# Attention runs of a graph network: address loads, window columns, and the turns of the third run at other places in the batch

**Trace summary.** One profiled execution on the slowest core, in us unless ns is written; L12 is line 12 of the kernel. 1 busy time (PEld: TensorE's weight loads), 2 busy tenths in 40 slices (PEclk: granted clock), 3 DMA queues, 4 the chain that ended last, 5 costly groups with the idle time before them and its releaser, 6 DMA issues. The chain is left out here.

```text
span 6716.4 us, 125109 instructions
## 1 busy us (share of the span) xinstructions
PE 4940.8 (74%) x17468; PEld 3007.0 (45%) x17468; DVE 4433.3 (66%) x12371; ACT 2607.8 (39%) x10329; POOL 4466.0 (66%) x4723
## 2 busy tenths in 40 slices
PE   9977777766666567777767777776877787666666
PEld 4445545434444344444434444444444444333333
DVE  5146656556666768787768887777666676655555
ACT  3310000000000057777757777766666666000000
POOL 0057777777777547777757777757666663677776
PEclk9988888877777778888878888886677676877777
DMA  6544444455555455555535555535444453444443
GB/s 207 153 137 122 123 122 122 117 151 166 169 166 165 141 161 159 158 159 154 159 106 148 152 153 148 152 97 144 131 133 132 130 141 88 135 116 116 116 115 107
DMA packets 505110, 935.58 MB, mean 139 GB/s; under 512 B 142585, under 2 KB 324114, under 8 KB 504185
## 3 DMA queue, kind: packets, MB, share of 16 engines
q0 software_dynamic: 220816, 608.37, 32.7%
q1 hardware_dynamic: 232144, 232.88, 11.5%
q10 hardware_dynamic: 51354, 86.34, 3.9%
HBM read 785.08 MB, written 142.07 MB: 138 GB/s over the span
## 5 line engine op out<-in xcount | busy, mean ns | idle before, releaser
L1905 POOL DMA_INDIRECT rows_a<-table,rows_tile x2310 | 2220.9, 961 | 968.6 <-issue 441.0
L919 PE MATMUL ps<-rows_a,hot_a 128*128 x4980 | 1774.3, 489 | 738.5 <-DMA rows_a<-table,rows_tile 219.8
L2266 ACT ACTIVATE weighed_a<-rows_a,ex_a 128x64 f32 x8532 | 2071.4, 336 | 173.1 <-issue 136.1
L2351 PE MATMUL ps<-weighed_a,hot_a 128*128 128x260 f32 x4980 | 2003.9, 520 | 81.7 <-ACT weighed_a L2266 61.7
L762 POOL DMA_INDIRECT rows_a<-table,rows_tile x1489 | 1413.3, 949 | 476.1 <-issue 295.6
L919 PEld LDWEIGHTS ps<-rows_a,hot_a 128*128 128x128 f32 x4980 | 1055.2, 237 | 1380.1 <-DVE agg L833 672.3
L833 DVE TENSOR_TENSOR agg<-agg,ps 128x256 f32 (+1 forms) x2490 | 1042.6, 419 | 925.8 <-PE ps L919 829.5
L2160 DVE TENSOR_TENSOR agg<-agg,ps 128x260 f32 x2490 | 1035.4, 416 | 351.7 <-PE ps L2351 229.2
L2351 PEld LDWEIGHTS ps<-weighed_a,hot_a 128*128 128x128 f32 x4980 | 1030.9, 241 | 344.2 <-issue 196.0
L762 POOL DMA_INDIRECT rows_a<-table,row x759 | 721.6, 951 | 231.9 <-issue 156.5
L2454 ACT ACTIVATE root_a<-mv_a,eps 128x1 f32<-128x1 f32 x49 | 14.4, 294 | 947.3 <-DVE mv_a L2483 726.0
(11 more groups left out here) (364 smaller groups left out, 4401.1 us busy)
## 6 DMA issues: line engine op xcount, KB each, us to landing
rows_a<-table SPq DMA_DIRECT2D x6528, 1.0 KB
hott_a<-hott_dram SPq DMA_DIRECT2D x156, 512.0 KB
rows_a<-table SPq DMA_DIRECT2D x4608, 1.0 KB
rows_a<-table,rows_tile POOLq DMA_INDIRECT x3799
table<-ob SPq DMA_DIRECT2D x48, 1024.0 KB, 4.4
rows_a<-table ACTq DMA_DIRECT2D x2304, 1.0 KB
hott_piece<-dloc_dram ACTq DMA_DIRECT2D x49, 544.0 KB
hott_dram<-hott_piece ACTq DMA_DIRECT2D x49, 544.0 KB
```

The lines of the kernel that those rows point to most:

```text
L919: nc.tensor.matmul(ps[n % banks][:, 0:width], hot[:, m % nbuf, j, :], mine[n % 4], start=True, stop=True).then_inc(step_done, 1)
L1905: nc.gpsimd.indirect_dma_start(out=rows[:, t % GRING, :], out_offset=None, in_=table, in_offset=bass.IndirectOffsetOnAxis(ap=index[:, t:t ...
L2266: ins = nc.scalar.mul(step_heads(weighed[:, s, :])[:, h, 0:DH], steps[s % 4][h], ex[:, k % GV, s, h:h + 1])
L2351: nc.tensor.matmul(ps[j % banks][:, 0:W4], hot[:, j, :], weighed[:, j, :], start=True, stop=True).then_inc(step_done, 1)
```

**Old kernel.**

| what | value |
|---|---|
| median of 3 runs | 6723.27 us (6719.29 to 6725.75) |
| profiled execution, its own time | 6718.15 us |
| its span | 6716.4 us |
| TensorE busy | 4940.8 us, 74% |
| VectorE busy | 4433.3 us, 66% |
| ScalarE busy | 2607.8 us, 39% |
| GpSimd busy | 4466.0 us, 66% |

**Reference program.**

```python
def _gat_layer(h, W, al, ar, src, dst, residual):
    N = h.shape[0]
    H, D = al.shape
    feat = (h @ W).reshape(N, H, D)
    el = jnp.sum(feat * al[None], axis=-1)
    er = jnp.sum(feat * ar[None], axis=-1)
    e = jax.nn.leaky_relu(el[src] + er[dst], NEG_SLOPE)
    m = jax.ops.segment_max(e, dst, num_segments=N)
    ...
    ex = jnp.exp(e - m[dst])
    den = jax.ops.segment_sum(ex, dst, num_segments=N)
    a = ex / jnp.maximum(den[dst], jnp.asarray(1e-09, ex.dtype))
    msg = a[:, :, None] * feat[src]
    out = jax.ops.segment_sum(msg, dst, num_segments=N)
    if residual:
        out = out + h.reshape(N, H, D)
    out = jax.nn.relu(out)
    return out.reshape(N, H * D)
h = _gat_layer(x, W0, al0, ar0, src, dst, residual=True)
h = _gat_layer(h, W1, al1, ar1, src, dst, residual=True)
h = _gat_layer(h, W2, al2, ar2, src, dst, residual=False)
```

**Patch.** In each attention batch VectorE loads the addresses of the next four block sums ahead of an addition and no longer behind it. The window of the next batch is filled and framed before VectorE's first weighing; TensorE turns it behind sum 2 and not 3, VectorE copies the turned window ahead of the long one-hot comparison, and the product of the logit columns comes ahead of sum 5 and not 6. In the third run the inversion of the root moves from step 0 to 6, the normalising from 1 to 9, TensorE's turn from 4 to 11 and its product from 12 to 15, and the normalised block is stored one batch later. The shares of weighing stay as they were. Beside that, the doubled keys are compared on VectorE at the end of the first attention table, not on GpSimd at its start, and stored after block 46, not 20; the transposed one-hots are made in 47 pieces of 18 steps, not 49 of 17.

```diff
 BY_DVE = (5, 12)
-HOTT = -(-S // NB)
+HOTT = 18
+PIECES = -(-S // HOTT)
...
             @block.gpsimd
             def _(pool):
                 nc.gpsimd.memset(er_all[:, NB:NBA, :], 0.0).then_inc(cleared, 1)
-                pool.wait_ge(keys_in, 16)
-                nc.gpsimd.tensor_scalar(twice[:], twice[:], iota_p[0:UG * H], None, ALU.is_equal).then_inc(twice_made, 1)
...
+                dve.wait_ge(keys_in, 16)
+                nc.vector.tensor_scalar(twice[:], twice[:], iota_p[0:UG * H], None, ALU.is_equal).then_inc(twice_made, 1)
...
-                    if i == 20:
+                    if i == NB - 3:
...
-            if at == 0 and before is not None and before % LAG == LAG - 1:
+            if at == 6 and before is not None and before % LAG == LAG - 1:
                 self.invert(dve, before // LAG)
...
-            if at == 1 and i >= LAG:
+            if at == 9 and i >= LAG:
                 self.normalise(dve, i - LAG)
...
-            if at == 4:
+            if at == 11:
                 if j:
                     pe.wait_ge(self.taken, j)
                 self.turn(pe, j, slot_bank)
-            elif at == 12:
+            elif at == 15:
                 self.times(pe, j, slot_bank)
...
-            normed, asked, taken = (BATCH_OF.get(k - q) for q in (KEPT_BEHIND, ASKED_BEHIND, BEHIND))
+            normed, asked, taken = (BATCH_OF.get(k - q) for q in (BEHIND, ASKED_BEHIND, BEHIND))
...
                     rescale(k, acc[0])
                     accumulate(k, 0, acc[0])
-                    weigh(k, BY_DVE[0])
-                    accumulate(k, 1, acc[1])
                     if n:
                         at = window(n)
                         fill(n)
                         frame(n, at)
+                    if BY_DVE:
+                        weigh(k, BY_DVE[0])
+                    accumulate(k, 1, acc[1])
                     accumulate(k, 2, acc[2])
+                    if n:
+                        copy_window(n)
                     if k != KG - 2:
                         one_hots(k, 1)
+                    rest_of = accs(k, 1)
                     accumulate(k, 3, acc[3])
-                    if n:
-                        copy_window(n)
-                    acc = accs(k, 1)
+                    acc = rest_of
                     accumulate(k, 4, acc[0])
                     if n:
                         within_rows(n)
+                    rest_of = accs(k, 2)
                     accumulate(k, 5, acc[1])
...
                     if n and n != KG - 1:
                         one_hots(n, 0)
+                    rest_of = accs(k, 3)
                     accumulate(k, 10, acc[2])
...
                     sums(k, 0, 1)
                     if n:
                         er_of_edges(n, 0, er_rows(n, 0))
-                    sums(k, 1, 3)
+                    sums(k, 1, 2)
                     if n:
                         er_of_edges(n, 1, er_rows(n, 1))
-                    sums(k, 3, 4)
+                    sums(k, 2, 3)
                     if n:
                         turn_window(n)
-                    sums(k, 4, 5)
+                    sums(k, 3, 5)
+                    if n:
+                        el_of_edges(n)
+                    sums(k, 5, 6)
                     if n:
                         er_of_edges(n, 2, er_rows(n, 2))
-                    sums(k, 5, 6)
-                    if n:
-                        el_of_edges(n)
```

More of the change, by code:

```diff
@@ L80 @@
 BY_DVE = (5, 12)
-HOTT = -(-S // NB)
+HOTT = 18
+PIECES = -(-S // HOTT)
+assert PIECES < NB and PIECES * HOTT <= SP_
 def by_pool(k):
@@ L209, in build @@
     key_dram = nc.dram_tensor("key_dram", (1, S * H), FP, kind="Internal").ap()
-    hott_dram = nc.dram_tensor("hott_dram", (P, NB * HOTT * P), BF, kind="Internal").ap()
+    hott_dram = nc.dram_tensor("hott_dram", (P, PIECES * HOTT * P), BF, kind="Internal").ap()
     twice_dram = nc.dram_tensor("twice_dram", (UG * H, S * H), FP, kind="Internal").ap()
@@ L1177, in act_end @@
         def act_end(self, act, i):
+            if i >= PIECES:
+                return
             act.wait_ge(self.piece_made, i + 1)
@@ L1180, in act_end @@
             act.wait_ge(self.piece_out, 16 * (i + 1))
-            if i + 1 < NB:
+            if i + 1 < PIECES:
                 self.load_piece(act, i + 1)
@@ L1207, in dve @@
                 nc.vector.tensor_scalar(a, a, self.inv[:, 1:2], None, ALU.mult).then_inc(self.unit, 1)
-            elif at == 9:
+            elif at == 9 and i < PIECES:
                 dve.wait_ge(self.piece_in, 16 * (i + 1))
@@ L1757, in sp @@
         def sp(self, sp, k):
-            normed, asked, taken = (BATCH_OF.get(k - q) for q in (KEPT_BEHIND, ASKED_BEHIND, BEHIND))
-            if normed is not None and normed >= LAG and k - KEPT_BEHIND < KG:
+            normed, asked, taken = (BATCH_OF.get(k - q) for q in (BEHIND, ASKED_BEHIND, BEHIND))
+            if normed is not None and normed >= LAG and k - BEHIND < KG:
                 self.keep(sp, normed - LAG)
@@ L2207, in _ @@
                     accumulate(k, 7, acc[3])
-                    weigh(k, BY_DVE[1])
-                    acc = accs(k, 2)
+                    if BY_DVE:
+                        weigh(k, BY_DVE[-1])
+                    acc = rest_of
                     accumulate(k, 8, acc[0])
@@ L2220, in _ @@
                     accumulate(k, 11, acc[3])
-                    acc = accs(k, 3)
+                    acc = rest_of
                     accumulate(k, 12, acc[0])
```

**After the run.** Faster: a run takes 2.7% less time than it did.

The changed kernel takes 6541.99 us (median of 4 runs, 6534.17 to 6547.07); beside it the kernel before took 6721.28 us. The ratio is 0.9734, with a 95% interval from 0.9717 to 0.9751: 179 us faster. The forecast was 6570 us, with a range from 6490 to 6655.

The account below looks back on a forecast made before the run. Each attention batch was taken as a loop of TensorE, VectorE and ScalarE with no engine saturated. 6723 - 108 - 15 - 45 gave about 6555, set at 6570 us since such sums seldom arrive whole; 8 in 10 between 6490 and 6655.

Parts of the forecast that it names:

- the third run's own places: Third attention run: removing TensorE's stand at sum four and VectorE's wait for the root saves 108 us, returning clock 15 us.
- TensorE's stand for the bank: Third run, ahead of the turn at sum four: TensorE waits for ScalarE's late copy, 1.4 us a batch over 49 batches.
- VectorE's wait for the root: Third run, head of every fourth batch: VectorE waits 30.3 us over the window, 0.8 us a batch over 49 batches.
- The clock: Third run: some of TensorE's granted clock, 0.71 against 0.88, comes back once the pauses are gone; estimated at 15 us.
- The column product one sum earlier, the loads included: All three runs: VectorE's wait for the window's column product shrinks, 0.3 us on each of 156 batches, 45 us.
- At sum eleven the bank is long free: Third run: with the turn moved to sum eleven, TensorE no longer waits for the bank ScalarE's copy frees.
- The prediction's way to slower: Window copy ahead of the long comparison makes VectorE wait 1.1 us in 156 batches, 172 us; end at 6835 us; slower 0.04.
- The comparison moved from GpSimd and the fewer pieces: Doubled-key comparison moved off GpSimd and two fewer pieces: counted as nothing.

**Why the time fell, and where the prediction was right and wrong.**

The main cause is one stand of TensorE in the third attention run. The turn of the normalised block at sum four needed a PSUM bank that ScalarE emptied only behind its seventh weighing. With nothing changed but that copy, issued behind the second weighing, the third run fell from 1168.9 to 1066.0 us and the kernel from 6720.1 to 6619.5 us. The second part are VectorE's address loads: with them alone put back, the changed kernel took 6601.7 us and not 6542.0, and its third run 1063.1 us and not 1003.8. These two, 103 and 59 us, make up nearly all of the 165 us by which the third run got shorter. The second is had only with the first: with the third run's pieces put back where they were, and the early loads and columns kept, the third run took 1147.2 us, 22 less than before.

- **The total.** The forecast of 6570 us was 28 us too high, and the range held the time. Faster was right. But the terms behind it did not come as they were put, and that the total came so near is in part luck: the third run's own places gave 107 us where 123 had been put on them, the parts shared by all three runs 58 us in the third and 5.5 in the others where 45 had been put, and these misses nearly cancel.
- **TensorE's stand for the bank: right in kind, too small in size.** The prediction priced it by its recorded wait, 1.4 us in each of 49 batches, 69 us. With the bank freed early and nothing else changed, the third run fell by 103 us. The step that failed is the price: a stand was counted by its own length. In the timeline of before a sum takes 0.68 us ahead of a stand of 2.37 us and 1.23 us some 3 us behind it, and over the third run TensorE's busy time fell from 918.4 to 817.7 us with the stand gone, with the same 3316 matmuls.
- **VectorE's wait for the root: too large.** It was put at 39 us. With turn and product late, but inversion and normalising as before, the kernel took 6632.5 us; with these moved as well, 6612.0. That is 20 us, half of the term.
- **The clock: taken as a small term of its own.** The prediction put 15 us on it. The mistake was to add the clock at the end and not to see it inside the price of the stand: with the bank freed early alone, the granted clock of the third run went from 0.70 to 0.78, and TensorE's busy time fell by 101 us where the run got 103 shorter. With the whole change the clock went to 0.84. In a pair of kernels with the sums on half their columns, whose clock is 0.53 and 0.54 in the third run, the whole change took 93 us off that run and not 165; so some 72 us go with the clock's rise at full width, as far as halved sums can stand for full ones.
- **The column product one sum earlier, the loads included, 45 us spread evenly over 156 batches: the wrong carrier and the wrong place.** VectorE's wait for that product did go, from 33.9 to 8.6 us in 800 us of the second run. But with the third run's own places changed and the columns early, and the loads late, the third run took 1063.1 us, against 1061.6 with its own places alone. The early loads gave 59 us there, and runs one and two together got only 5.5 us shorter by the whole change. The step that failed is the sentence that the wait lies on the chain to the exponential: ScalarE's wait for the logits stayed the same in the second run, 143.5 and 144.3 us in 800 us. The loads were named in half a clause and given no price of their own, though the trace of before has idle stretches of VectorE behind a load, ahead of the block's statistics, 0.5 us a time (third run, 4700 to 5600 us):

```profile
DVE st_l L1670 <- issue: 17.8, 36, 0.8
```

- **"At sum eleven the bank is long free": true, but the turn now waits there for the normalised block**, 94.9 us over 45 batches, 2.1 us each. That this cost little is argued and not shown. Two other stands went: TensorE's wait for the top's scan is 1.5 us (35.8 before), that for the growth factor 22.5 (38.4 before); one grew, that for the carries between rows (`flat_a`), from 2.1 to 28.4.
- **The prediction's way to slower** was that the copy of the window, ahead of the long comparison, holds VectorE in every batch. It did not come: runs one and two are 4.7 and 0.8 us shorter, not longer.
- **The comparison moved from GpSimd and the fewer pieces, counted as nothing:** no effect shows. The first exponential of run one comes at 2455.1 us (2459.2 before), and at 2454.8 in a kernel in which only the third run's places are changed.

Why runs one and two kept so little is shown in part. GpSimd issues 79 gathers per 100 us there, as if it set the pace; with 86 of 770 gathers left out of each run, runs one and two still took 987.7 and 990.8 us, so it does not. The batches of under 20 us did become 0.38 us shorter in the second run, but those of 20 us and more, at a clock of 0.57 to 0.76, went from 8 to 15 of 51 (12 of 51 in two other traces of the same loads and columns, 6 to 11 in three without them). TensorE's busy time rose from 769 to 784 us in run one and from 767 to 797 in run two, while its clock fell from 0.84 and 0.85 to 0.82 and 0.80. With the sums on half their columns and the same gathers left out of both kernels, where 49 of 51 batches of the second run ran evenly, the changed kernel was 25.9 and 26.8 us shorter in these runs than the kernel before. So there is a saving, and it is not kept when TensorE has full sums to do. That the clock's swings alone give it back, and not TensorE's longer sums as such, is argued from the rows and not shown, since the halved kernels change both.

VectorE's address loads behind a long operation fit what the Trainium skill says in "Perfetto Trace Analysis", section "DVE / Act Engine Instruction (TENSOR_ADD, Activation, etc)": the sequencer hands an instruction on and is then free for the next while the first still waits. The trace agrees: behind a comparison of 1.21 us the load leaves no idle stretch, behind VectorE's weighing of 0.41 us it left 0.49 us.

**What to carry to other kernels.**

Price a short stand of TensorE by an experiment that removes its cause, not by the recorded wait: here 57.7 us of waiting cost 103. Look for address loads that stand behind one short operation, and put them behind long ones (here two stand behind a comparison of 1.21 us, one behind two scans of 0.4 us each). It was worth 59 us in the third run, and at most 4 us in each of the others. A wait that disappears from the list need not be a gain: in the second run VectorE's wait for the column product fell by 25 us in 800 and the run got 0.8 us shorter. Nor does one row of the engine at the end of the chain decide it: the early loads brought their 59 us while ScalarE's wait for the logits stayed at 2.1 us a batch.

**What the runs showed of the hardware that was not expected.**

- With half the columns in the sums TensorE was granted less clock and not more: 0.55 over the second run of the changed kernel, where it was 0.81 with all columns and the same gathers left out, although 776 of 962.5 us count as busy. At 0.55 it stands near the lower of its two levels, 1.2 of 2.4 GHz. The Trainium skill, "TensorE: Matmul & The Clock Gate", section "What's actually happening", says that "the default state is throttled, and activity releases the throttle"; this pair fits it, with half the columns in its sums, and so does the third run, whose clock rose from 0.70 to 0.78 when its stand for the bank was taken away.
- At this low but even clock the halved kernels' batches were as short as the better ones at full width: 18.74 us (median) against 18.74 (average of those under 20 us) in the second run of the changed kernel.
- A load of four addresses behind a weighing of 0.41 us shows as 0.49 us of idle VectorE; a load behind a comparison of 1.21 us does not show.
